# First attention: bins counted for three column tiles first, for nine more around the spread of block 0's rows

### What is the reference?

```python
def _L0_gnn_ref(X, A, W, r):
    Wh = X @ W.T
    s_i = Wh @ r[:256, 0]
    s_j = Wh @ r[256:, 0]
    e = s_i[:, None] + s_j[None, :]
    e = jnp.where(e >= 0, e, 0.2 * e)
    e = jnp.where(A == 0, -jnp.inf, e)
    attention = jax.nn.softmax(e, axis=1)
    return jax.nn.gelu(attention @ Wh, approximate=False)

x = x + _L0_gnn_ref(_layernorm(x, axis=-1), adj, L0_gnn_W, L0_gnn_r)
x = x + _L0_ffn_ref(...)
...
```

### What does the change do?

The tiles of the first attention are counted in four groups instead of three: 0 to 2, 3 to 11, 12 to 20, 21 to 25. Group 0 has just the tiles of block 0 and needs no store any more (its transposes, copy and store go). Group 1 is counted by TensorE in banks 3 to 5: six chunks ahead of the products that spread block 0's rows, twenty behind them. VectorE turns its counts into `q_cols` after the fourth chunk of block 0, ScalarE makes its exponential after the eighth, and SyncE stores it in the way of the later groups, `q_cols` by single elements to `qd`, before it loads the rows of block 1. Block 1's first product waits until group 1's counts have been read. The old groups 1 and 2 keep their places as 2 and 3.

```diff
--- before.py
+++ after.py
@@ -67,7 +67,8 @@
 IDLE_PRODUCTS = 32
 IN_VALUES = 6
 SIDES = (0, 12, T)
-GROUPS = ((0, 12), (12, 21), (21, T))
+GROUPS = ((0, 3), (3, 12), (12, 21), (21, T))
+BEHIND_FIRST = 6
 
 
 def at(start, size):
@@ -315,7 +316,7 @@
                     self.center = words(k, P)
                 self.above = words(k, T * H * B // 2).bitcast(BF16)
                 k += T * H * B // 2
-                n_cpos = T * H * B if H > 1 else 12 * B
+                n_cpos = T * H * B if H > 1 else 9 * B
                 self.cpos = words(k, n_cpos)
                 k += n_cpos
                 self.ones_row = words(k, P)
@@ -327,7 +328,8 @@
                 if H > 1:
                     k = max(k, other_end)
                     self.center = words(k + P, P)
-                self.qt = words(k, L.NQ * P)
+                if H > 1:
+                    self.qt = words(k, L.NQ * P)
                 self.own = words(k, P)[0:L.H * T, :]
                 k += L.NQ * P
                 assert k <= ARENA, (tag, k)
@@ -855,7 +857,7 @@
 
                 t0, t1 = GROUPS[g]
                 if g == 0:
-                    return [bank[5 + (t - t0) // 8][:, at((t - t0) % 8 * 64, 64)] for t in range(t0, t1)]
+                    return [bank[2][:, at((t - t0) * 64, 64)] for t in range(t0, t1)]
                 return [bank[3 + (t - t0) // 3][:, at(D + 1 + (t - t0) % 3 * 64, 64)] for t in range(t0, t1)]
 
             def group_count(self, pe, g, c):
@@ -870,7 +872,7 @@
 
             def first_count_tensor(self, pe):
                 pe.wait_ge(self.edge_ready, 1)
-                for b in (5, 6):
+                for b in (2, 3, 4, 5):
                     pe.matmul(bank[b][:, :], zeros[:, 0:P], zeros[:, :], start=True, stop=True)
                 pe.wait_ge(self.above_ready, 1)
                 for c in range(T):
@@ -878,29 +880,30 @@
                         pe.wait_ge(mask_ready, c // 2 + 1)
                     last = self.group_count(pe, 0, c)
                 last.then_inc(self.counted, 1)
-                pe.wait_ge(self.exps, 1)
-                t0, t1 = GROUPS[0]
-                for q in range(2):
-                    pe.transpose(bank[4][0:t1 - t0, q * P:(q + 1) * P], q_cols[:, q * T + t0:q * T + t1], ident[:, :]
-                                 ).then_inc(self.qt_ready, 1)
+
+                for c in range(BEHIND_FIRST):
+                    self.group_count(pe, 1, c)
                 for q in range(2):
                     pe.wait_ge(self.spread_diag, q + 1)
                     pe.matmul(bank[6 + q][:, 0:self.nt * P], self.ones_row, self.spread[q], start=True, stop=True
                               ).then_inc(self.spread_done, 1)
+                for c in range(BEHIND_FIRST, T):
+                    last = self.group_count(pe, 1, c)
+                last.then_inc(self.counted, 1)
 
             def group_found(self, v, g):
 
                 t0, t1 = GROUPS[g]
                 n, B = t1 - t0, self.L.B
-                per = 8 if g == 0 else 3
-                first = 5 if g == 0 else 3
+                per = 3
+                first = 2 if g == 0 else 3
                 at_ = 0 if g == 0 else D + 1
                 for b in range(-(-n // per)):
                     w = min(per, n - b * per) * B
                     v.tensor_scalar(self.cpos[:, b * per * B:b * per * B + w], bank[first + b][:, at_:at_ + w], 0.0,
                                     None, ALU.is_gt).then_inc(self.cpos_done, 1)
 
-            CPOS = (2, 5, 7)
+            CPOS = (1, 4, 7, 9)
 
             def group_rows(self, v, g):
 
@@ -940,8 +942,6 @@
                     last.then_inc(self.spread_diag, 1)
                 v.wait_ge(self.spread_done, 2)
                 v.tensor_copy(self.rows[0][:, self.L.W:2 * self.L.W], bank[7][:, 0:self.L.W]).then_inc(self.row_kept, 1)
-                v.wait_ge(self.qt_ready, 2)
-                v.tensor_copy(self.qt[0:t1 - t0, 0:2 * P], bank[4][0:t1 - t0, 0:2 * P]).then_inc(self.qt_copied, 1)
                 v.wait_ge(self.row_kept, 2)
 
             def group_scalar(self, a, g):
@@ -960,30 +960,20 @@
             def group_sync(self, sp, g):
 
                 t0, t1 = GROUPS[g]
-                if g == 0:
-                    sp.wait_ge(self.qt_copied, 1)
-                    sp.dma_start(qd[0:2 * T, :].rearrange("(q r) p -> r q p", r=T)[t0:t1],
-                                 self.qt[0:t1 - t0, 0:2 * P].rearrange("r (q p) -> r q p", p=P)
-                                 ).then_inc(self.q_stored, 16)
-                    sp.wait_ge(self.q_stored, 16)
-                    return
                 sp.wait_ge(self.exps, g + 1)
                 for q in range(2):
                     sp.dma_start(qd[q * T + t0:q * T + t1, :].rearrange("t p -> p t"),
                                  q_cols[:, q * T + t0:q * T + t1], allow_slow_non_contiguous=True
                                  ).then_inc(self.q_stored, 16)
-                sp.wait_ge(self.q_stored, 16 + 32 * g)
+                sp.wait_ge(self.q_stored, 32 * g)
 
             def single_sync(self, sp):
                 L = self.L
                 q_all = qd[0:2 * T, :].rearrange("(r t) p -> r (t p)", t=T)
-                self.group_sync(sp, 0)
                 for b in range(1, L.blocks + 1):
                     r, w = b % 2, L.W if b < L.blocks else L.tail
-                    if b == 4:
-                        self.group_sync(sp, 1)
-                    if b == 7:
-                        self.group_sync(sp, 2)
+                    if b in (1, 4, 7):
+                        self.group_sync(sp, b // 3 + 1)
                     sp.wait_ge(self.rows_free[r], b // 2 + 1)
                     sp.dma_start(self.rows[r].rearrange("p (q w) -> p q w", w=L.W)[:, :, 0:w],
                                  q_all[:, b * L.W:b * L.W + w].partition_broadcast(P)).then_inc(self.rows_loaded[r], 16)
@@ -1101,10 +1091,10 @@
 
             RING = 8
 
-            def each_chunk(self, eng, body):
+            def each_chunk(self, eng, body, first=0):
 
                 R = self.RING
-                with eng.Fori(0, T // R) as i:
+                with eng.Fori(first, T // R) as i:
                     for q in range(R):
                         body(R * i + q, q, i)
                 for q in range(T % R):
@@ -1131,20 +1121,26 @@
                         a.wait_ge(self.exp_used[s], used + 1)
                         a.activation(self.exp_bank[s][:, 0:nt * P], self.rows[r][:, 0:nt * P], ACT.Exp,
                                      bias=s_all[:, at(c, 1)]).then_inc(self.exp_ready[s], 1)
-                    self.each_chunk(a, chunk)
+                    if b == 0:
+                        for q in range(self.RING):
+                            chunk(q, q, 0)
+                        self.group_scalar(a, 1)
+                        self.each_chunk(a, chunk, 1)
+                    else:
+                        self.each_chunk(a, chunk)
 
                 def exp_again():
                     a.activation(self.exp_spare, ones_t[:, 0:1], ACT.Exp)
 
                 for b in range(3):
                     block_of(b, self.nt)
-                self.group_scalar(a, 1)
+                self.group_scalar(a, 2)
                 block_of(3, self.nt)
                 a.wait_ge(self.banks_free[0], 3)
                 self.gelu_pairs(a, 0, 4)
                 exp_again()
                 block_of(4, self.nt)
-                self.group_scalar(a, 2)
+                self.group_scalar(a, 3)
                 for b in range(5, 7):
                     block_of(b, self.nt)
                 a.wait_ge(self.banks_free[1], 4)
@@ -1185,7 +1181,7 @@
                     r = b % 2
                     v.wait_ge(self.acc_done[r], b // 2 + 1)
                     if b in (1, 3):
-                        self.group_found(v, b // 2 + 1)
+                        self.group_found(v, b // 2 + 2)
                     for n in range(nt):
                         last = v.reciprocal(rden[:, n:n + 1], bank[3 * r + n][:, D:D + 1])
                     last.then_inc(self.b_done, 1)
@@ -1221,8 +1217,12 @@
                             second_shift(v, q)
                         if q == 3 and b > 0:
                             normalise(b - 1, nt_)
+                        if q == 3 and b == 0:
+                            v.wait_ge(self.counted, 2)
+                            self.group_found(v, 1)
+                            self.group_rows(v, 1)
                     if b in (2, 4):
-                        self.group_rows(v, b // 2)
+                        self.group_rows(v, b // 2 + 1)
                     if b == 5:
                         add_pairs(0, 4)
                     if b == 6:
@@ -1263,8 +1263,10 @@
                 def block_of(b, nt):
 
                     r = b % 2
-                    group = {1: 1, 3: 2}.get(b)
+                    group = {1: 2, 3: 3}.get(b)
                     pe.wait_ge(self.banks_free[r], b // 2 + 1)
+                    if b == 1:
```

(1 more changed line is left out.)

### What does the profiler show before the change?

The page is one execution under the profiler, slowest core; times in us unless marked ns, Lnnn a source line. Parts: engine busy times, 40 slices in busy tenths (PEclk is TensorE's granted clock), DMA queues, the critical chain, the costliest instruction groups (busy, mean ns, idle before and its releaser), DMA issues.

```text
span 1815.9 us, 41552 instructions
## 1 busy us (share of the span) xinstructions
PE 1664.2 (92%) x13344; PEld 1538.0 (85%) x13345; DVE 929.7 (51%) x2185; ACT 953.4 (53%) x2191; POOL 351.2 (19%) x315
## 2 busy tenths in 40 slices
PE   4799999999799997778989989989988999999998
PEld 3588788778799996657989989989987999999997
DVE  4578868788522221548878868867771111111111
ACT  1133444444333333467989979889834344434433
POOL 2110000000166665310000000000002333333332
PEclk9899999999899998889999999999999999999999
DMA  9990000104388886400000000000185666666664
GB/s 160 107 170 10 9 10 9 38 18 165 123 208 208 208 208 155 150 15 13 14 13 18 9 19 13 9 19 17 46 295 189 174 180 186 181 176 181 190 176 96
DMA packets 85580, 189.95 MB, mean 105 GB/s; under 512 B 13209, under 2 KB 59545, under 8 KB 76665
## 3 DMA queue, kind: packets, MB, share of 16 engines
q1 hardware_dynamic: 53177, 139.39, 23.3%
q0 software_dynamic: 31504, 48.97, 17.3%
q10 hardware_dynamic: 816, 0.53, 0.1%
HBM read 188.98 MB, written 33.11 MB: 122 GB/s over the span
## 4 chain that ended last, share of the span: by engine, by line
PE 51%; DVE 4%; issue 2%; ACT 1%; DMA 1%; DVEq 0%; POOL 0%; ACTq 0%; POOLq 0%
PE bank L1703 23%; PE bank L2187 12%; PE bank L2226 11%; PE bank L663 1%; PE bank L666 1%; PE bank L2194 1%; ACT arena L1427 1%; DMA arena<-qd 1%; DVE arena L1546 0%; DVE arena L1548 0%; PE bank L2088 0%; DVE arena L1464 0%; PE bank L653 0%; DVE X L2022 0%; DVE arena L1470 0%
## 5 line engine op out<-in xcount | busy, mean ns | idle before, releaser
L1703 PE MATMUL bank<-arena 128*128 128x195 bf16 x5408 | 473.6, 249 | 38.3 <-DVE arena L1548 20.2
L1703 PEld LDWEIGHTS bank<-arena 128*128 128x128 fp8e4 x5408 | 468.8, 98 | 43.0 <-issue 41.4
L1427 ACT ACTIVATE arena<-arena,m_row 128x512 fp8e5<-128x512 f32 (+1 forms) x672 | 402.4, 678 | 70.9 <-DVE arena L1548 48.2
L2187 PEld LDWEIGHTS bank<-X,arena 128*128 128x128 f32 x2832 | 335.7, 193 | 10.0 <-issue 3.7
L2187 PE MATMUL bank<-X,arena 128*128 128x128 f32 x2832 | 338.8, 277 | 0.3
L2290 DVE TENSOR_TENSOR arena<-bank,X 128x256 f32<-128x256 f32 x118 | 50.1, 425 | 563.3 <-PE bank L2226 514.3
L1274 PE MATMUL bank<-arena 128*128 (+1 forms) x1352 | 312.5, 386 | 17.3 <-DVE arena L1180 15.0
L2226 PE MATMUL bank<-arena,X 128*128 x1416 | 325.0, 379 | 1.4 <-ACT X L2264 1.4
L1274 PEld LDWEIGHTS bank<-arena 128*128 128x128 f32 x1352 | 252.5, 191 | 58.5 <-issue 23.7
L2226 PEld LDWEIGHTS bank<-arena,X 128*128 128x128 f32 x1416 | 259.9, 190 | 32.4 <-issue 1.9
L1132 ACT ACTIVATE bank<-arena,s_all 128x384 f32<-128x384 f32 (+1 forms) x234 | 133.7, 573 | 187.6 <-DVE arena L1172 183.6
(11 more groups left out here) (240 smaller groups left out, 1336.7 us busy)
## 6 DMA issues: line engine op xcount, KB each, us to landing
arena<-m1w SPq DMA_DIRECT2D x67, 1024.0 KB, 10.8
arena<-m0w SPq DMA_DIRECT2D x67, 512.0 KB
xs<-X SPq DMA_DIRECT2D x4, 1664.0 KB, 6.8
arena<-qd SPq DMA_DIRECT2D x25, 256.0 KB, 3.2
arena<-adjT POOLq DMA_DIRECT2D x13, 448.0 KB, 12.7
arena<-adjT POOLq DMA_DIRECT2D x13, 384.0 KB, 10.8
xe<-zeros POOLq DMA_DIRECT2D x1, 3456.0 KB, 22.0
X<-x_in SPq DMA_DIRECT2D x2, 1664.0 KB, 11.4
```

The lines of the kernel that those rows point to most:

```text
L1427: last = a.activation(self.sign[slot].bitcast(F8W)[:, q * W:q * W + nt * P], self.row[r][:, 0:nt * P], ACT.Sigmoid, scale=STEEP, bias=self ...
L1703: last = pe.matmul(bank[rb * NT + n][:, kind * KW:(kind + 1) * KW], self.split[slot][kind].bitcast(F8)[:, q * W + n * P:q * W + (n + 1) * ...
L2187: last = pe.matmul(bank[2 * s + c // 4][:, c % 4 * P:(c % 4 + 1) * P], self.W1[s][:, k * HID + c * P:k * HID + (c + 1) * P], self.rxt[s][: ...
```

### How fast was the old version?

| | us |
|---|---|
| time, median of 3 runs | 1821.03 (1820.1 to 1821.04) |
| span of the profiled execution | 1815.9 |
| busy PE / DVE / ACT / POOL | 1664.2 / 929.7 / 953.4 / 351.2 |
| last issue of a mask load (L223) | 112.09 |
| first row load for block 1 issued (L988) | 92.75 |
| DMA share of 16 engines, 124 to 132 us (the fill of xe with zeros among it) | 1.02 to 1.03 |
| DMA share, 136 to 144 us | 0.00 to 0.03 |

### What happened to the run time?

The kernel now needs 0.76% more time.

| | before | after |
|---|---|---|
| time, median | 1820.62 us (4 runs, 1820.1 to 1821.04) | 1832.04 us (4 runs, 1830.96 to 1835.05) |
| ratio | | 1.0076, 95% interval 1.0063 to 1.0089 |
| span of the profiled execution | 1815.9 us | 1829.9 us |
| busy PE / DVE | 1664.2 / 929.7 us | 1665.1 / 929.2 us |

The changed kernel is 11.4 us slower by the medians. The ratio is not the quotient of the two medians, which is 1.0063; with its interval it puts the loss between 11.5 and 16.2 us. PE and DVE have hardly more or less work than before: the time went into waiting. The timeline of the changed kernel shows where (start, duration, engine, line, operation, count, idle time before it and what ended that). It answers to the earlier trace rows.

A forecast was written before the change was run, and what follows sets the result against it. The prediction took the mask load until 125.6 us, then PE from block 1 on, to bound the kernel. No gain, 8.5 us for the late store and 1.5 us for PE's clock made +10 us: 1831 us, range 1822 to 1840.

The forecast's parts named there:

- It was needed for block 4, on idle queues: Store of group 1, before the change: said to be needed only for block 4; now block 1's rows wait for it.
- The early start of block 0 gains nothing: Block 0 starts near 77 instead of 88.0 us, but block 1 still waits for the mask at 125.6: gain 0.
- Queues take turns packet by packet: Group 1's store beside the mask: 144 turns of 0.26 us, 37 us; block 1 starts about 8.5 us late.
- TensorE restarts at its lower clock, 1.5 to 2 us: Start of block 1: PE, idle since 119 us, runs four microseconds at the lower clock, costing 1.5 to 2 us.
- The sum: Whole kernel: 0 + 8.5 + 1.5 = +10 us, 1831 us predicted; slower given 0.78.
- The two terms on the path: Block 1: its start about 8.5 us late behind store and row load, and 1.5 us for PE's lower clock.
- The strongest other way: Store beside the mask: small packets bunch, it lands in some 10 us, block 1 gains 1 to 4: 1817 us; faster 0.06.

### Why was the prediction right, and where its terms were off?

**The main cause, shown.** The changed kernel is 11.4 us slower because the vectors of tiles 3 to 11 now go to DRAM as 2304 single elements, beside a saturated mask load, and block 1's row load waits for them: 45.4 us from issue to landing. Before, the same tiles were stored as rows of 512 bytes, which took 4.7 us. The element store alone, added to the kernel before, cost 12.9 us (ratio 1.0076, as for the whole change). In the changed kernel with the store put back to rows, it took 4.6 us and the time was that of the kernel before (ratio 0.9999, 0.9988 to 1.0009).

**"It was needed for block 4, on idle queues": misread.** That holds for the first store by elements of the kernel before. The tiles of this store were needed for block 1 before as well, and their store stood in front of the same row load, by rows. What was new was its form. The forecast did price the new form, so its sum doesn't suffer from the misreading.

**"The early start of block 0 gains nothing": right.** The forecast was that block 1 waits for the mask until about 125.6 us in any case. With the store by rows block 0 ended 10 us earlier and block 1 still began at 125.62 us, right with the last mask piece. In the changed kernel block 0 started at 76.35 us, where 77 had been said, and PE ended it at 115.6 us, 3 us sooner than forecast, which only made its idle time longer.

**"Queues take turns packet by packet": right in kind, short in size.** The forecast was that each of the 144 elements of a DMA engine waits for one mask packet, 0.26 us a turn, so that the store lands near 128 us and block 1's rows near 134 us. The queues show 310 packets against 310 and 298 against 299 in stretches of 5 us, so the turns are there. But the turns took about 41 us instead of 37, as some were longer, and 3 to 4 us passed between the issue and the first of them: 45.4 us from issue to landing where 40 had been said. Issued 2.3 us earlier than forecast, the store still landed 3 us later. The row load took 7.2 us where 6 had been said. Block 1 started 13.3 us late at PE, not 8.5. On idle queues a store of the same size took 16.9 us, so the mask beside it is what made it late. The Trainium skill ("DMA: Bandwidth & Descriptors", section "Queues, rings and completion order") says that an engine takes its rings in rotation and switches only between packets, with 9 to 17 descriptors to a packet as typical. The rotation is what the trace shows. The figure is not: from the page's figure 9 to 16 turns an engine would be estimated for this store, and the trace has one turn for each element, 144. Here the measurement decides.

**"TensorE restarts at its lower clock, 1.5 to 2 us": right in kind, a little short.** After 24 us of idle time the granted clock was 0.50 (1.2 GHz) and block 1 took 2.5 us longer. The forecast had counted four microseconds at the lower clock; the trace shows 0.50 from the start of block 1 at 140.71 to 144 us and still 0.74 on average between 144 and 148 us. With the store by rows, block 1 came after 10.6 us of idle time and took 45.5 us; with 44 products of zeros in that gap it took 43.1 us: a price of 2.4 us.

**The sum.** +10 us were forecast and 1831 us as the time, 1832.04 us came. The two terms on the path, forecast as 8.5 and 1.5 us, were really 13.3 + 2.5 = 15.8 us, and that is how late block 1 ended. The time came out nearer to the forecast than its terms, since 2.7 us of waits in block 3, which the profile puts to no engine, were missing after the change, and since the trace of before, from which all was read, was of an execution about 3 us quicker than the median of the timed ones. The agreement to 1 us is partly luck.

**The strongest other way, fallen.** It was that small packets go in bunches, the store lands in 10 us and the mask gains. No stretch shows bunches, and the mask did not gain: its last piece was issued at 113.9 instead of 112.1 us. Even on idle queues a store of this size took more than 10 us, 16.9.

**Left open.** Why turns grew to 0.32 and 0.37 us in two stretches of the changed kernel, and to 0.96 us where only three tiles were stored at a time. Also some 6 of the 8.6 us that the kernel with the store by rows won by its idle products: they lie in waits that the profile puts to no engine. In block 3, which has the same work in all these kernels, the profiled executions took from 41.1 to 46.6 us.

### What carries over to other kernels?

Before work is split so that its first part comes sooner, ask for each other part what must be ready when, and in what form it gets there: here nine tiles left the group that was stored by rows for one that is stored by single elements, in front of a load that the next block needs. Count a store beside a saturated queue in its own packets, each at one packet time of the other queue: 144 an engine at 0.26 us are 37 us, though they hold 9 KB together. That was the least here: the nine tiles took 45.4 us from issue to landing, and where only three tiles were stored, the 48 turns of an engine, 12.5 us by this count, took 33 us from issue to landing. The Trainium skill ("DMA: Bandwidth & Descriptors", section "Rules for kernel authors") warns that a non-contiguous last dimension becomes one descriptor per element; this trace agrees, with 2336 packets for the 2304 elements and their two issues, and two transposes on TensorE that turn them into 18 rows brought 45.4 us down to 4.6 us. And an earlier start in front of a fixed arrival, here the mask at 125.6 us, buys only idle time, which TensorE pays for with its clock: 2.4 us after 10.6 us of it.

### What did the runs show of the hardware that had not been expected?

- Fewer elements can cost more each. With nine tiles stored at a time a turn took 0.26 us for most of the time, with three tiles 0.96 us on average between 92 and 98 us, and then the other queue was held up as well: all queues together had moved about 107 GB/s until 92 us, fell to 28 GB/s between 92 and 98 us, and the mask ended 20.4 us later than in the kernel before.
- On idle queues a store by single elements lands long after its packets are through. The 2336 packets of such a store all lay between 214 and 217 us, yet the row load that waited for it could be issued only at 230.60 us, 16.9 us after the store's own issue at 213.71 us.
- With the store by rows, 44 products of zeros that nobody reads, between two blocks, made the kernel 8.6 us faster (1814.81 against 1823.43 us), and 0.45% faster than the kernel before (1823.03 us). 2.4 us of the 8.6 are the clock in block 1; for the rest no cause was shown.
